# An output loop moved into an LSTM recurrence: logits, running sums and weighting step by step

### What does this kernel compute?

```python
def step(carry, xp):
    h, c = carry
    gates = xp + h @ W_hh.T
    i, f, g, o = jnp.split(gates, 4, axis=-1)
    c = jax.nn.sigmoid(f) * c + jax.nn.sigmoid(i) * jnp.tanh(g)
    h = jax.nn.sigmoid(o) * jnp.tanh(c)
    return ((h, c), h)
...
lstm_out = _lstm(x, W_ih, W_hh, b_ih, b_hh)
logits = jnp.einsum('bth,lh->btl', lstm_out, W_lin) + b_lin
g = jax.lax.stop_gradient(jnp.argmax(logits, axis=-1).astype(lstm_out.dtype))[..., None]
w = g * lstm_out
inc = jnp.cumsum(w, axis=1)
prefix = inc - w
suffix = inc[:, -1:, :] - inc
return 2.0 * lstm_out + prefix * fw_att + suffix * bw_att
```

### Which lines change?

The first output loop is made inside the recurrence, one step of 64 tokens at a time, from step 55 on (the first 54 are warm-up). TensorE makes the logits of the state just finished by two f32 products behind the input products, into free columns of the gates' banks; VectorE picks, ScalarE scales, GpSimd adds. Sums run within each segment. Behind the recurrence, one scan over the 64 segment sums gives each segment its offset with the total in it, and GpSimd and ScalarE add it, about half of each block each, in place of ScalarE's second-loop addition. The check of the warm-up moves between the residual additions.

```diff
 (TensorE, in the loop over the steps)
+            def step_logits(u, kc, opens):
+                pe.wait_ge(h_out[kc], u)
+                return pe.matmul(logit_at(u), wdiff[:, kc, :], hid_at(kc, u - 1), start=opens, stop=False,
+                                 skip_group_check=True)
...
                 next_group(t)
-
+                if t > WARM:
+                    if k == 2:
+                        pe.wait_ge(cin[1], 2 * t + 2)
+                    reach(pe, w_ready, t - WARM - 1)
+                    opens = k != 1 or t // GROUP + 1 == N_GROUPS
+                    step_logits(t, 0, opens)
+                    step_logits(t, 1, False).then_inc(logit_psum, 1)
+
+            pe.wait_ge(w_ready, L - 1)
+            step_logits(STEPS, 0, True)
+            step_logits(STEPS, 1, False).then_inc(logit_psum, 1)
...
-            for h in range(HALVES):
-                pe.wait_ge(h_out[h], STEPS)
-            for n in range(N):
-                reach(pe, w_ready, n - AHEAD + 1)
-                logits(n).then_inc(logit_psum, 1)
...
 (VectorE)
+            def pick(l):
+
+                dve.wait_ge(logit_psum, l + 1)
+                reach(dve, run_ready, l - 2)
+                reach(dve, share_ready, l - 2)
+                return dve.scalar_tensor_tensor(picked[l % 3][:], logit_at(WARM + l + 1), margin[:, 0:1],
+                                                hid_at(0, WARM + l), ALU.is_gt, ALU.mult)
...
                     low_h(h, new, full_at(h, t), S).then_inc(h2_out[h], 1)
-
+                if t > WARM:
+                    pick(t - WARM - 1).then_inc(w_ready, 1)
...
+            dve.tensor_tensor_scan(off[:, 1:S + 1], ones[:, 0:S], ends[1][:], 0.0, ALU.mult, ALU.add)\
+                .then_inc(off_step, 1)
...
+            dve.tensor_scalar(offp[:], off[:, 0:S], fmb[:, 0:1], totb[:, 0:1], ALU.mult, ALU.add)\
+                .then_inc(off_ready, 1)
...
-            for n in range(N):
-                dve.wait_ge(logit_psum, n + 1)
-
-                reach(dve, share_ready, n - AHEAD + 1)
-                chosen(n).then_inc(w_ready, 1)
-                dve.wait_ge(w_ready, n + 1)
-                reach(dve, inc_ready, n)
-                summed(n).then_inc(inc_ready, 1)
...
 (GpSimd, in the loop over the steps)
+                m = t - WARM - 2
+                if m >= 0:
+                    pool.wait_ge(w_ready, m + 1)
+                    pool.wait_ge(run_zero, 1)
+                    reach(pool, run_ready, m)
+                    reach(pool, incs_ready, m - 1)
+                    pool.tensor_tensor(run[(m + 1) % 2][:], run[m % 2][:], picked[m % 3][:], ALU.add)\
+                        .then_inc(run_ready, 1)
+                    weigh(m)
+                if m >= 1:
+                    finish(m - 1)
...
+            for n in range(N):
+                k0, k1 = new_segments(n)
+                k1 = (k0 + k1 + 1) // 2
+                at = sums[:, k0 * L:k1 * L].rearrange("p (k l) -> p k l", l=L)
+                pool.tensor_tensor(at, at, offp[:, k0:k1].unsqueeze(2).broadcast_to([P, k1 - k0, L]), ALU.add)\
+                    .then_inc(off_pool, 1)
...
 (ScalarE, in the loop over the steps)
+                l = t - WARM
+                if l >= 2:
+                    shared(l - 2)
+                if l >= 0:
+                    act.wait_ge(h_out[0], t + 1)
+                    reach(act, weighed, l - 2)
+                    act.activation(twice[l % 3][:], hid_at(0, t), ACT.Copy, scale=2.0).then_inc(twice_ready, 1)
+                if l >= 3:
+                    increments(l - 3)
...
+            for n in range(N):
+                k0, k1 = new_segments(n)
+                for k in range((k0 + k1 + 1) // 2, k1):
+                    at = sums[:, k * L:(k + 1) * L]
+                    ins = act.activation(at, at, ACT.Identity, bias=offp[:, k:k + 1])
+                ins.then_inc(off_act, 1)
```

More of the change, by code:

```diff
@@ L1160, in scan_phase @@
         w = [sb(f"w{i}", [P, OUT]) for i in range(AHEAD)]
-        share = [sb(f"share{i}", [P, OUT]) for i in range(AHEAD)]
-        incs = [sb(f"incs{i}", [P, OUT]) for i in range(AHEAD)]
+        picked = [sb(f"picked{i}", [P, S]) for i in range(3)]
+        twice = [sb(f"twice{i}", [P, S]) for i in range(3)]
+        share = [sb(f"share{i}", [P, S]) for i in range(2)]
+        part = [sb(f"part{i}", [P, S]) for i in range(2)]
+        incs = [sb(f"incs{i}", [P, S]) for i in range(2)]
+        run = [sb(f"run{i}", [P, S]) for i in range(2)]
+        ends = [sb(f"ends{i}", [P, S]) for i in range(2)]
+        off = sb("off", [P, S + 1])
+        offp = sb("offp", [P, S])
         inc = sb("inc", [P, T])
@@ L1186, in scan_phase, with logit_at, sums_at, new_segments @@
         p_part = [gp[1][0][0], gp[1][0][1], gp[1][1][0], gp[1][1][1]]
+        p_joint = gp[0][0][0]
         def gates(s, half, pair):
             return gp[s][half][pair][:, 0:G2 * COLS].rearrange("p (g t k) -> p g t k", g=G2, t=GROUP)
+        def logit_at(u):
+            s, k = u // GROUP % 2, u % GROUP
+            return ((gp[1 - s][1][1], gp[1 - s][0][0], gp[s][1][1])[k])[:, G2 * COLS:G2 * COLS + S]
+        def sums_at(m):
+            return sums[:].rearrange("p (k l) -> p k l", l=L)[:, :, m]
+        def new_segments(n):
+            return -(-n * OUT // L), -(-(n + 1) * OUT // L)
         def hid_at(half, t):
@@ L1223, in scan_phase @@
         solo_over = sem("solo_over")
-        ones_ready = sem("ones_ready")
+        run_zero = sem("run_zero")
+        run_ready = sem("run_ready")
+        weighed = sem("weighed")
+        tail_step = sem("tail_step")
+        off_step = sem("off_step")
+        off_ready = sem("off_ready")
+        last_ready = sem("last_ready")
+        off_pool = sem("off_pool")
+        off_act = sem("off_act")
         logit_psum = sem("logit_psum")
         w_ready = sem("w_ready")
-        inc_ready = sem("inc_ready")
-        tot_ready = sem("tot_ready")
         twice_ready = sem("twice_ready")
@@ L1232, in scan_phase @@
         incs_ready = sem("incs_ready")
-        weighted = sem("weighted")
         part_sum = sem("part_sum")
-        part_ready = sem("part_ready")
         part_psum = sem("part_psum")
@@ L1254, in _, with weigh, finish @@
         def _(pool):
+            def weigh(m):
+                pool.wait_ge(share_ready, m + 1)
+                pool.wait_ge(twice_ready, m + 1)
+                reach(pool, part_sum, m - 1)
+                pool.tensor_tensor(part[m % 2][:], share[m % 2][:], twice[m % 3][:], ALU.add).then_inc(weighed, 1)
+            def finish(m):
+                pool.wait_ge(weighed, m + 1)
+                pool.wait_ge(incs_ready, m + 1)
+                pool.tensor_tensor(sums_at(m), part[m % 2][:], incs[m % 2][:], ALU.add).then_inc(part_sum, 1)
+            pool.memset(run[0][:], 0.0).then_inc(run_zero, 1)
             for t in range(STEPS):
@@ L1261, in _ @@
                     full_h(pool, h, full_at(h, t), S).then_inc(h_out[h], 1)
[L1263 to L1274, removed]
+                m = t - WARM - 2
[9 more added lines that the diff above has]
+                    finish(m - 1)
+            weigh(L - 2)
+            finish(L - 3)
+            weigh(L - 1)
+            pool.wait_ge(off_ready, 1)
+            pool.wait_ge(last_ready, 2)
+            for n in range(N):
[4 more added lines that the diff above has]
+                    .then_inc(off_pool, 1)
         @block.sync
@@ L1294, in tanh_c, with shared, increments @@
                 return act.activation(tc[:, h, 0:n], cpair[:, h, new, 1:2 * n:2], ACT.Tanh, scale=0.5)
+            def shared(m):
+                act.wait_ge(w_ready, m + 1)
+                reach(act, weighed, m - 1)
+                act.activation(share[m % 2][:], picked[m % 3][:], ACT.Copy, scale=nfw[:, 0:1]).then_inc(share_ready, 1)
+            def increments(m):
+                act.wait_ge(run_ready, m + 1)
+                reach(act, part_sum, m - 1)
+                act.activation(incs[m % 2][:], run[(m + 1) % 2][:], ACT.Copy, scale=fmb[:, 0:1])\
+                    .then_inc(incs_ready, 1)
             for t in range(STEPS):
@@ L1306, in _ @@
                     tanh_c(h, (t + 1) % 2, S).then_inc(tc_ready[h], 1)
[L1308 to L1323, removed]
-            for n in range(N):
-                act.wait_ge(part_sum, n + 1)
-                act.activation(sums[:, cols(n)], sums[:, cols(n)], ACT.Identity, bias=totb[:, 0:1])\
-                    .then_inc(part_ready, 1)
+                l = t - WARM
[7 more added lines that the diff above has]
+                    increments(l - 3)
+            increments(L - 3)
+            shared(L - 2)
+            shared(L - 1)
+            act.wait_ge(off_ready, 1)
+            act.wait_ge(last_ready, 2)
+            for n in range(N):
+                k0, k1 = new_segments(n)
[3 more added lines that the diff above has]
+                ins.then_inc(off_act, 1)
             act.wait_ge(broken_ready, 1)
@@ L1410, in turned @@
                 return mm
```

(63 more changed lines are left out.)

### Where does the old version spend its time?

How to read it: one execution, slowest core, us unless ns; L and a number is a source line. 1 busy time by engine, 2 the same in 40 slices (tenths; PEclk the granted TensorE clock), 3 DMA queues, 4 the chain that set the end, 5 groups by cost and what they waited for, 6 DMA issues and landing times.

```text
span 640.8 us, 24027 instructions; the slowest of 8 cores (634.3 to 640.8 us)
## 1 busy us (share of the span) xinstructions
PE 588.4 (92%) x9885; PEld 541.2 (84%) x9885; DVE 478.6 (75%) x1656; ACT 381.8 (60%) x1267; POOL 266.4 (42%) x447
## 2 busy tenths in 40 slices
PE   2996999999988868999999999999999999999783
PEld 1685888888876757999999999999999999999533
DVE  5687888788856997677777777777777777777794
ACT  4685888777746995555554554554544545545484
POOL 4477877777775441222222222222222222222184
PEclk9999999999999998999999999999999999999897
DMA  6620101110000000000000000000000000000005
GB/s 163 183 66 19 35 18 34 34 34 3 2 1 0 3 1 2 4 2 4 3 5 3 4 4 3 4 3 4 3 3 3 5 3 3 4 3 4 3 0 150
DMA packets 12400, 13.13 MB, mean 20 GB/s; under 512 B 1656, under 2 KB 11262, under 8 KB 12032
## 3 DMA queue, kind: packets, MB, share of 16 engines
q1 hardware_dynamic: 12288, 11.56, 6.6%
HBM read 9.20 MB, written 2.36 MB: 18 GB/s over the span
## 4 chain that ended last, share of the span: by engine, by line
PE 54%; DVE 3%; issue 2%; POOL 1%; ACT 1%; DVEq 0%; POOLq 0%; ACTq 0%
PE g L1374 28%; PE g L62 25%; PE g L1408 1%; DVE w L1525 1%; DVE cpair L1469 1%; PE g L1402 1%; DVE inc L1530 0%; POOL sums L1267 0%; DVE inc L1534 0%; DVE cpair L1464 0%; POOL sums L1273 0%; DVE hop L1478 0%; ACT gi L1286 0%; ACT incs L1321 0%; ACT tc L1294 0%
## 5 line engine op out<-in xcount | busy, mean ns | idle before, releaser
L1374 PE MATMUL g<-hop,whh 128*128 128x64 f16 x6000 | 205.0, 193 | 2.8 <-DVE hop L1474 2.2
L1374 PEld LDWEIGHTS g<-hop,whh 128*128 128x128 f16 x6000 | 196.4, 98 | 6.2 <-DVE hop L1474 2.6
L62 PE MATMUL g<-xr_words,wih 128*128 128x192 f16 (+3 forms) x2112 | 192.4, 244 | 2.1 <-PEq L106 2.1
L62 PEld LDWEIGHTS g<-xr_words,wih 128*128 128x128 f16 x2112 | 167.0, 98 | 2.4 <-issue 2.2
L1286 ACT ACTIVATE gi<-g 128x128 f32<-128x128 f32 x252 | 56.4, 275 | 145.2 <-PE g L1374 142.4
L1200 POOL TENSOR_TENSOR hid<-fo,tc 128x64 f32<-128x64 f32 x144 | 49.3, 363 | 156.2 <-ACT tc L1294 156.1
L1464 DVE SCALAR_TENSOR_TENSOR cpair<-gi 128x64 f32<-128x64 f32 x252 | 49.8, 227 | 81.3 <-ACT gi L1286 81.3
L1469 DVE TENSOR_TENSOR_SCAN cpair<-fo,cpair 128x128 f32<-128x128 f32 x252 | 93.3, 412 | 0.0
L1200 POOL TENSOR_TENSOR warm_h<-fo,tc 128x64 f32<-128x64 f32 x108 | 36.6, 357 | 122.8 <-ACT tc L1294 122.8
L1294 ACT ACTIVATE tc<-cpair 128x64 f32<-128x64 f32 x252 | 65.7, 261 | 30.9 <-DVE cpair L1469 24.0
L1289 ACT ACTIVATE fo<-g 128x128 f32<-128x128 f32 x252 | 73.8, 293 | 1.6
(11 more groups left out here) (169 smaller groups left out, 754.8 us busy)
## 6 DMA issues: line engine op xcount, KB each, us to landing
xc<-x SPq DMA_DIRECT2D x16, 256.0 KB, 2.9
out<-inc SPq DMA_DIRECT2D x9, 256.0 KB, 3.0
xr_words<-w_ih SPq DMA_DIRECT2D x1, 1024.0 KB
xr_words<-w_hh SPq DMA_DIRECT2D x1, 1024.0 KB, 8.0
wun_both<-w_spline SPq DMA_DIRECT2D x3, 256.0 KB, 6.3
rows<-txt SPq DMA_DIRECT2D x2, 256.0 KB, 7.6
ekT_both<-w_ih SPq DMA_DIRECT2D x1, 512.0 KB
squares<-w_qkv SPq DMA_DIRECT2D x1, 384.0 KB, 7.4
```

The lines of the kernel that those rows point to most:

```text
L62: return pe.matmul(out[:, g, :, cols], wih[:, wp, kc, m, :], xr[:, xp, kc, l0:l0 + GROUP, k0 + cols.start:k0 + cols.stop], start=(opens an ...
L1374: last = pe.matmul(gates(s, half, m // 2)[:, m % 2, k, :], whh[:, part[0], kc, half * 4 + m, :], hop[:, par, part[1], kc, :], start=False, ...
```

### How long did it take before?

| What | us |
|---|---|
| median of 3 runs | 642.43 |
| profiled execution | 643.47 |
| its span, slowest core (the cores: 634.3 to 640.8) | 640.8 |
| TensorE busy | 588.4 (92%) |
| VectorE busy | 478.6 (75%) |
| ScalarE busy | 381.8 (60%) |
| GpSimd busy | 266.4 (42%) |
| one GpSimd addition of the first loop, 128 x 512 f32 | 1.28 |
| one VectorE addition of a residual, 128 x 512 f32 | 0.69 |
| one GpSimd product of a step, 128 x 64 f32 | 0.363 |

### What happened to the run time?

The edit cost 1.5% of the run time.

The changed kernel takes 651.9 us (median of 4 runs, 650.69 to 652.72) against 642.1 us (median of 4, 641.4 to 642.58): a ratio of 1.0152, 95% interval 1.0132 to 1.0172, so 9.8 us slower. Slower was forecast, but by 4 us, and the size was wrong.

What follows compares the result with a forecast made beforehand. TensorE and the recurrence were taken to bound each step together. 642.4 us plus 24 us for the f32 products in 68 steps, less 20 us saved in the tail, gave 646.4 us; predicted 646 us, range 633 to 658.

Steps and rivals of the forecast that it cites:

- TensorE had no gap to fill: In each recurrence step: input matmuls fill the 1.08 us wait almost exactly, so anything more on TensorE lengthens the 2.85 us step.
- the other engines' additions fit into their idle time: In each recurrence step: the extra work of ScalarE, VectorE and GpSimd fits into their idle time.
- The price of the pairs: In each recurrence step: four f32 load-and-multiply pairs at an estimated 0.11 us each, 0.44 us a step on TensorE.
- 0.08 us a step given back: At the recurrent matmuls: starting later, they find all operands ready, which gives back some 0.08 us a step.
- the saving behind the recurrence: From the last state to the last ScalarE block: 29 us shrink to 9 us, a saving of 20 us.
- 29.0 us of old output loop: Behind the recurrence, before the change: last state at 604.49 us, last ScalarE block ending at 633.48, taken as 29 us.
- a short chain: Behind the recurrence, after the change: one small logit and short VectorE operations, about 2.3 us.
- nine blocks of 0.75 us: In the new tail: nine blocks shared by GpSimd and ScalarE, about 0.75 us each, by half of GpSimd's 1.28 us block.
- Transposes, additions and stores follow as before: Behind the shortened output loop: the transposes, additions and stores were forecast to follow as before.

### Why the forecast had the direction and missed the size

**The main cause of the slowdown: four f32 load-and-multiply pairs a step on an engine without free time.** A step was 2.85 us before and is 3.24 us. Two f32 products, four pairs, hold TensorE for 0.46 us between the input matmuls and the next step, while the f16 states with which the step begins are already written. That lengthens the recurrence by 26.6 us, and the 16.8 us saved behind it do not cover this. Adding only these products to the kernel before gave the same 229.2 us of kept states and 24.3 us more time in all; one product of the two brought the stretch to 213.3 us; one f16 product in their place brought it back to 202.9 us (202.6 before) and the kernel to 625.4 us against 643.7, with all the moved work of the other engines kept.

**The forecast that TensorE had no gap to fill was right.** It was read from steps of 2.85 us whose 48 state and 16 input matmuls follow one another without a break, and from the steps at the end, which have no input matmuls, idle for 1.08 us and last about as long (2.73 and 2.83 us). So was the forecast that the other engines' additions fit into their idle time: with them in place, and one f16 product of 0.03 us where the two f32 products were, the step is 2.84 us.

**The price of the pairs was sized a little low.** The forecast took 0.11 us a pair, from two f32 loads in 0.30 us where one takes 0.19, and 0.08 us a step given back by state matmuls that no longer wait: 0.36 us a step, 24 us. (68 x 0.36 is 24.5; the sum carried 24.) Measured were 0.46 and 0.07 us, 0.39 a step, 26.6 us. The four loads begin 0.113 us apart whether 64 or 32 columns are multiplied, so the load was the right term for most of the price. Not all of it goes by the loads: the first f16 load follows the last f32 load by 0.09 us with 64 columns and by 0.02 with 32, and four pairs of 32 columns took 0.39 us in place of 0.46. The Trainium skill, TensorE: Matmul & The Clock Gate, section "LDWEIGHTS (loading the stationary operand)", gives a load by its columns divided by 1.2, in ns: 107 ns for 128 columns, an estimate. The trace agrees in the spacing of the loads, 113 ns, while the duration that it records for one is 191 ns. The Trainium skill, TensorE: Matmul & The Clock Gate, section "Weight-path perf modes — Fast Weight Load (FWL) and DoubleRow", says that the fast weight load is not used for f32. The trace agrees as far as it goes: f16 pairs take 1.42 / 48 = 0.030 us and f32 pairs 0.46 / 4 = 0.115; no run shows that the fast load is the reason.

**The step that failed most is the size of the saving behind the recurrence, 20 us forecast.** The forecast took it as 29.0 us of old output loop, less 2.3 us for a short chain, less nine blocks of 0.75 us, with everything behind them unchanged. Measured were 16.8 us, in the mean of the cores: 17.6 saved from the last state to the last residual addition, 0.8 lost from there to the end. Four terms were off:

- The old loop was 29.0 us on the core that was read, but 27.5 us on four of the eight cores and 28.9 to 29.0 on the other four, 28.2 in the mean. The four long ones are those whose TensorE was at half clock for some 3 us as the loop began. That is 0.8 us less to save.
- The chain from the last state to the first block of offsets took 635.01 - 631.83 = 3.2 us (on all eight cores), not 2.3. The last logits had to wait for the choice of the step before them: TensorE began them at 632.49 us, 0.66 us after the state was there.
- The nine shared blocks took 7.0 us, not 6.75. ScalarE's 28 short additions, 0.25 us each, set the pace, and not GpSimd's nine in 5.85 us. The forecast's 0.75 us a block was said to be half of GpSimd's 1.28 us, which is 0.64 and about what GpSimd's took (5.85 / 9 = 0.65); it came close to ScalarE's 0.78 without naming it, which is luck.
- "Transposes, additions and stores follow as before" held less well than was forecast: from the last ScalarE block to the end of the span it was 7.8 us in the mean of the cores and is 9.0. Of these 1.2 us, 0.4 come ahead of the start of the last residual addition (1.0 to 1.7 us before, 1.9 to 2.0 after). There the check of the warm-up, moved between the residual additions, has two operations of 0.40 us right ahead of the last pairs of additions, and VectorE starts its last addition about 1.2 us after the last transpose ends, where it was 0.7; that the check is the cause was not tried. The other 0.8 us come behind that start, where the cores of one execution differ by 1.6 us before and 2.3 after, and the kernel that keeps the old output and only adds the products shows 6.0 to 10.0 us; so whether they belong to the change stays open. Nor was TensorE's granted clock lower over its transposes than before: 0.64 in the mean from 636 to 642 us, and 0.65 from 628 to 634 us before, on the slowest core of each.

So 24 - 20 = +4 us was forecast, and 26.6 - 17.6 + 0.8 = +9.8 came out: 2.6 us from the recurrence and 3.2 from the tail. The two terms were off by 11% and 16%, both in the same direction, and their small difference was off by more than its own size. For the same reason the right direction is in part luck: errors of this size the other way would have given a faster kernel.

### What carries over to other kernels?

Work moved under a loop is hidden only on engines that have a gap in that loop. Read the gap of each engine separately: here the three engines with the most moved operations gave theirs for nothing, and TensorE paid for four small pairs 68 times, which cost more (26.6 us) than taking the loop away saved (16.8). A small f32 product costs mostly its weight loads, here at 64 and at 32 columns; nine f32 products over 512 columns load as many weights as nine over 64. And where a forecast is the difference of two large terms, size each to well under the difference, or keep the range wide; and read a stage's length on all cores before it goes into the sum, as the old loop was 1.5 us longer on the core that was read than on half of the others.

### What was not expected of the hardware?

In the kernel before, on its slowest core, the granted clock of TensorE fell to half (1.2 of 2.4 GHz) as the output loop began, while TensorE was busy. From the windows of that core (us; busy us and instructions of TensorE, its loads, VectorE, ScalarE, GpSimd; granted clock; DMA share and GB/s):

```profile
598.00:601.00 3.00, 1.75 (x48) 1.51 (x48) 2.23 (x10) 1.54 (x8) 0.72 (x3) 1.00 0.00 0
...
604.00:605.00 1.00, 0.37 (x1) 0.30 (x2) 0.90 (x5) 0.73 (x3) 0.49 (x2) 0.96 0.00 0
605.00:606.00 1.00, 1.00 (x2) 0.34 (x1) 0.93 (x6) 0.00 (x0) 0.00 (x0) 0.50 0.00 0
...
609.00:610.00 1.00, 1.00 (x6) 0.52 (x4) 0.99 (x1) 0.99 (x2) 0.13 (x1) 1.00 0.00 0
```

Ahead of it TensorE had idled three times, 1.09, 1.08 and 1.68 us, behind each of the last three steps. Cores 3, 4 and 6 fell to half in the same place, also for some 3 us; cores 0, 2, 5 and 7 kept the full clock, with idle times that agree within 0.01 us where they were read (1.08, 1.08 and 1.68 us on core 2). The last four are those whose loop, up to the last ScalarE block, took 27.5 us and not 28.9. With the f32 products alone added to this kernel, TensorE idled only 0.56, 0.56, 0.38 and 0.59 us there on the slowest core, and all eight cores kept the full clock. Why equal steps end at either clock stays open. Core 2 over the first three microseconds of its loop:

```profile
600.00:603.00 3.00, 3.00 (x8) 1.33 (x9) 2.86 (x10) 0.34 (x2) 0.00 (x0) 1.00 0.00 0
```

In the changed kernel the clock fell to half inside a stretch in which TensorE stood idle, from 633.2 to 636.2 us, and stayed there over its first transposes; all eight cores show it, for some 6 us:

```profile
633.00:634.00 1.00, 0.20 (x2) 0.01 (x1) 0.69 (x3) 0.35 (x1) 0.49 (x2) 0.75 0.00 0
634.00:636.00 2.00, 0.00 (x0) 0.00 (x0) 2.00 (x9) 0.99 (x4) 1.26 (x3) 0.50 0.01 4
636.00:638.00 2.00, 1.75 (x9) 1.76 (x10) 1.19 (x2) 2.00 (x10) 2.00 (x4) 0.50 0.02 4
638.00:640.00 2.00, 2.00 (x11) 2.00 (x10) 1.68 (x4) 2.00 (x10) 2.00 (x4) 0.50 0.47 137
```

The other surprise is the pair of 32 columns: halving the columns changed nothing in the spacing of the f32 loads, 0.113 us, but brought the f16 load behind them 0.07 us nearer.
